# Attention blocks by halves of the queries, masks between evacuations, and two first counts of a group moved to VectorE

**Trace summary.** How to read it: one execution, slowest core, us unless ns; L and a number is a source line. 1 busy time by engine, 2 the same in 40 slices (tenths; PEclk the granted TensorE clock), 3 DMA queues, 4 the chain that set the end, 5 groups by cost and what they waited for, 6 DMA issues and landing times. The chain is left out here.

```text
span 6484.3 us, 106007 instructions
## 1 busy us (share of the span) xinstructions
PE 4868.0 (75%) x24652; PEld 2263.7 (35%) x24652; DVE 4920.3 (76%) x8051; ACT 5030.5 (78%) x8882; POOL 3425.4 (53%) x6900
## 2 busy tenths in 40 slices
PE   7875677777777787777777777677777777666888
PEld 4443222333332332323333333233333233224665
DVE  6664887888887877878878877788888788765665
ACT  3434987999988997989989989899989899862333
POOL 2222655666656665656656666566666566542221
PEclk9888888888888888888888888888988888888998
DMA  4342111111111111111111111111111111113332
GB/s 146 139 163 99 50 41 44 49 50 50 51 49 41 52 49 41 49 42 49 51 49 51 49 48 48 45 50 48 47 49 50 44 48 50 44 36 110 113 115 76
DMA packets 398215, 400.82 MB, mean 62 GB/s; under 512 B 206320, under 2 KB 273904, under 8 KB 397296
## 3 DMA queue, kind: packets, MB, share of 16 engines
q1 hardware_dynamic: 397296, 391.50, 19.3%
HBM read 288.36 MB, written 102.24 MB: 60 GB/s over the span
## 5 line engine op out<-in xcount | busy, mean ns | idle before, releaser
L946 ACT ACTIVATE sign_out<-Z,tneg 128x1024 bf16<-128x1024 f32 x3072 | 3511.0, 1145 | 261.0 <-DVE Z L1117 166.6
L1117 DVE TENSOR_SCALAR_CACHE_REDUCE Z<-ps_s,shift_in 128x1024 f32<-128x1024 f32 x1024 | 1298.2, 1280 | 606.4 <-PE ps_s L1235 535.4
L806 POOL TENSOR_SCALAR Y<-Z,y_scale,y_bias 128x1024 f32<-128x1024 f32 x1024 | 1385.7, 1360 | 224.9 <-issue 176.2
L969 ACT ACTIVATE PR<-ps_d 128x512 f32<-128x512 f32 x2048 | 1213.5, 593 | 333.1 <-PE ps_m L1268 189.1
L1252 PE MATMUL ps_d<-qa,ka 128*128 128x512 bf16 x2048 | 873.2, 426 | 755.5 <-DVE M L1107 622.5
L1268 PE MATMUL ps_m<-PR,v_in 128*64 128x512 f32 x4096 | 1150.0, 641 | 349.6 <-ACT PR L969 349.6
L1128 DVE MAX8 cand<-Y 128x8 f32<-128x1024 f32 x1024 | 1234.1, 1215 | 0.0
L1233 PE MATMUL ps_s<-ka,qa 128*128 128x512 bf16 x2048 | 886.1, 433 | 247.8 <-DVE Z L1117 163.7
L1123 DVE TENSOR_SCALAR Y<-Y 128x1024 int32<-128x1024 int32 x1024 | 786.9, 768 | 176.3 <-POOL Y L806 176.3
L1257 PEld LDWEIGHTS ps_d<-identb,M 128*128 128x128 bf16 x8192 | 708.8, 108 | 603.6 <-issue 210.2
L1257 PE MATMUL ps_d<-identb,M 128*128 128x128 bf16 x8192 | 886.3, 237 | 0.0
(11 more groups left out here) (173 smaller groups left out, 5380.0 us busy)
## 6 DMA issues: line engine op xcount, KB each, us to landing
qa<-q_parts SPq DMA_DIRECT2D x512, 128.0 KB
ka<-k_parts SPq DMA_DIRECT2D x256, 128.0 KB
ka<-k_parts SPq DMA_DIRECT2D x512, 64.0 KB
qb<-q_parts SPq DMA_DIRECT2D x256, 128.0 KB
kb<-k_parts SPq DMA_DIRECT2D x512, 64.0 KB
q_parts<-p_qp SPq DMA_DIRECT2D x16, 1536.0 KB, 5.2
k_parts<-p_kp SPq DMA_DIRECT2D x16, 1536.0 KB, 5.2
att<-oT SPq DMA_DIRECT2D x256, 66.0 KB
```

The lines of the kernel that those rows point to most:

```text
L806: nc.gpsimd.tensor_scalar(Y[t % YRING][:, :], zo[:, t, :], y_scale[:, t:t + 1], y_bias[:, t:t + 1], ALU.mult, ALU.add).then_inc(y_ready, 1)
L946: nc.scalar.activation(sign_out[t % 2][:, :], source[:, t, :], ACT.Sign, bias=at[:, t:t + 1], scale=BELOW, accum_out=acc[r][:, t:t + 1]).t ...
L969: nc.scalar.activation(PR[j % PRING][:, :], ps_d[j % DB][:, :], ACT.Exp, scale=SCALE).then_inc(exp_done, 1)
L1117: nc.vector.tensor_scalar(zn[:, t, :], ps_s[t % 2][:, :], shift_in[old][:, t:t + 1], None, ALU.add, ALU.max, accum_out=top[:, t:t + 1]).th ...
```

**Timings so far.**

| what | value |
|---|---|
| median of three runs | 6485.11 us |
| profiled execution, its span | 6486.04 us, 6484.3 us |
| busy share of the span: PE, DVE, ACT, POOL | 75%, 76%, 78%, 53% |
| busy in the stretch 3000 to 4000 us: PE, DVE, ACT, POOL | 769.81, 805.59, 911.16, 613.47 us |
| sign count of ScalarE (L946), 128x1024, x3072 | 3511.0 us, 1145 ns each |
| evacuation (L1117), 128x1024, x1024 | 1298.2 us, 1280 ns each |
| mask (L1107), 128x1024, x1024 | 700.7 us, 748 ns each |
| exponential (L969), 128x512, x2048 | 1213.5 us, 593 ns each |
| DVE's wait for the flag's input (L1016) in 3000 to 4000 us | 11.9 us in 26 waits |

**Task.**

```python
q = split_heads(x @ Wq + bq); k = split_heads(x @ Wk + bk); v = split_heads(x @ Wv + bv)
scores = jnp.einsum('bhnd,bhmd->bhnm', q, k) / jnp.sqrt(jnp.float32(hd))     # N = 1024, hd = 32
threshold = jax.lax.top_k(scores, N // 2)[0][..., -1:]
scores = jnp.where(scores < threshold, jnp.float32(-1000000000.0), scores)
out = jnp.einsum('bhnm,bhmd->bhnd', jax.nn.softmax(scores, axis=-1), v)
```

**Patch.** Four things change together. The 16 blocks of a group's output go by halves of the queries (all eight key tiles of the first 512 queries, then of the second), so that the first blocks need only the first four masks; products with v follow block by block instead of in pairs, and the ring PR of exponentials has 8 buffers instead of 4. VectorE interleaves masks and evacuations, with the flag between. Scores of later tiles stand elsewhere in TensorE's order. Of the eight first counts of a group VectorE does the last two, in the ranking loop, and GpSimd turns their counts into the form that Sign gives; ScalarE's loop of first counts has six turns, each with an exponential.

```diff
-        PRING = 4
+        PRING = 8
...
-        PAIRS = T
-        CNT = 3 * T
+
+        FA = 6
+        CNT = 2 * T + FA
...
+                    nc.gpsimd.tensor_scalar(guess[:, :], shift_in[old][:, :], 1.0, None, ALU.mult)
...
                     pool.wait_ge(counted, after_first(k))
+                    pool.wait_ge(counted_dve, (T - FA) * (k + 2))
                     pool.sem_inc(passed_pool, 1)
+
+                    nc.gpsimd.tensor_scalar(acc[0][:, FA:T], above[:, FA:T], 2.0, -float(N), ALU.mult, ALU.add)
+                    pool.drain()
...
                     if steady or k > 2 or j >= PRING:
-                        act.wait_ge(pv_done, PAIRS * g + (j - PRING) // 2 + 1)
+                        act.wait_ge(pv_done, BLK * g + j - PRING + 1)
...
-                for t in range(T):
+                for t in range(FA):
                     if do_a:
                         first(t)
-                    if do_d and t >= 1 and t < 7:
-                        exponent(t + 3)
+                    if do_d:
+                        exponent(t + 4)
...
                     for t in range(4):
                         drop(t)
+                if do_a:
+                    evacuate(0)
+                    evacuate(1)
                 if do_c:
                     dve.wait_ge(miss_ready, k)
                     reduce_flag().then_inc(flag_ready, 1)
-                if do_d:
-                    for t in range(4, T):
+                for t in range(4, 6):
+                    if do_d:
                         drop(t)
-                if do_a:
-                    for t in range(2):
-                        evacuate(t)
+                    if do_a:
+                        evacuate(t - 2)
...
                     dve.drain().then_inc(exact, 1)
-                if do_a:
-                    for t in range(2, 6):
-                        evacuate(t)
+                for t in range(6, T):
+                    if do_d:
+                        drop(t)
+                    if do_a:
+                        evacuate(t - 2)
+                def first(t):
...
+                    nc.vector.tensor_scalar(marks[:, :], zn[:, t, :], guess[:, t:t + 1], None, ALU.is_gt,
+                                            ALU.add, accum_out=above[:, t:t + 1]).then_inc(counted_dve, 1)
...
-                if do_c:
-                    for t in range(2, T):
+                for t in range(2, T):
+                    if do_c:
                         if t + 1 < T:
                             turn_y(t + 1)
                         rank(t)
+                    if do_a and FA <= t + 4 < T:
+                        first(t + 4)
...
-                    t, nh = j // NB, j % NB
+                    t, nh = j % T, j // T
...
-                for j in range(DB, BLK + DB):
-                    if do_a and j - DB < T - 2:
-                        scores(2 + j - DB)
-                    if do_d:
-                        if j < BLK:
-                            distance(j)
-                        if j >= DB + 1 and (j - DB) % NB == 1:
-                            products((j - DB) // NB)
+                    if do_d and j >= DB:
+                        product(j - DB)
+                    if do_a and j < DB - 1:
+                        scores(2 + j)
+                    if do_a and DB <= j < DB + 4:
+                        scores(4 + j - DB)
```

More of the change, by code:

```diff
@@ L601, in attend @@
         acc = [sb(f"acc{r}", [P, T]) for r in range(3)]
+        above, guess = sb("above", [P, T]), sb("guess", [P, T])
+        marks = sb("marks", [P, N], BF16)
         move, square, far = sb("move", [P, T]), sb("square", [P, T]), sb("far", [P, T])
@@ L651, in attend @@
         counted = sem("counted")
+        counted_dve = sem("counted_dve")
         p0_ready = sem("p0_ready")
@@ L711, in after_second @@
         def after_second(k):
-            return CNT * k + 2 * T
+            return CNT * k + FA + T
         def after_first(k):
-            return T if isinstance(k, int) and k < 0 else CNT * k + 3 * T
+            return FA if isinstance(k, int) and k < 0 else CNT * k + 2 * FA + T
         def after_third(k):
-            return CNT * k + (3 if isinstance(k, int) and k == GROUPS - 1 else 4) * T
+            return CNT * k + (FA if isinstance(k, int) and k == GROUPS - 1 else 2 * FA) + 2 * T
         @block.sync
@@ L754, in iteration @@
                     if steady or k - 3 >= 0:
-                        sp.wait_ge(pv_done, PAIRS * (k - 2))
+                        sp.wait_ge(pv_done, BLK * (k - 2))
                     load_d(k - 1, 1 - par)
@@ L952, in first @@
                     act.wait_ge(evac_done, T * (k + 1) + t + 1)
-                    sign(0, t, zn, tneg[old], after_first(k) - T + t)
+                    sign(0, t, zn, tneg[old], after_first(k) - FA + t)
                 def second(t):
@@ L972, in copy_product @@
                 def copy_product():
-                    act.wait_ge(pv_done, PAIRS * (g + 1))
+                    act.wait_ge(pv_done, BLK * (g + 1))
                     if steady or k >= 4:
@@ L1111, in evacuate @@
                     dve.wait_ge(s_done, T * (k + 1) + t + 1)
+                    if do_d:
+                        dve.wait_ge(m_ready, T * (k - 2) + t + 1)
                     if t == 0:
@@ L1181, in iteration @@
                     dve.drain().then_inc(exact, 1)
-                if do_a:
-                    for t in range(2, 6):
-                        evacuate(t)
+                for t in range(6, T):
+                    if do_d:
+                        drop(t)
+                    if do_a:
+                        evacuate(t - 2)
+                def first(t):
+                    if t == FA:
+                        dve.wait_ge(p0_ready, k + 2)
+                        if steady or k >= 0:
+                            dve.wait_ge(p1_ready, k + 1)
+                    dve.wait_ge(evac_done, T * (k + 1) + t + 1)
+                    wait(dve, counted_dve, (T - FA) * (k + 1) + t - FA)
+                    nc.vector.tensor_scalar(marks[:, :], zn[:, t, :], guess[:, t:t + 1], None, ALU.is_gt,
+                                            ALU.add, accum_out=above[:, t:t + 1]).then_inc(counted_dve, 1)
                 if do_c:
@@ L1245, in distance @@
                         pe.wait_ge(rows_loaded[par], turn(k, par, -2, 16 * AUGS) + 16 * AUGS)
-                    if j < NB:
+                    if t == 0:
                         pe.wait_ge(m_ready, T * g + T // NB * (nh + 1))
@@ L1260, in distance, with product @@
                     last.then_inc(d_done, 1)
-                def products(t):
-                    pe.wait_ge(exp_done, BLK * g + NB * (t + 1))
-                    if t == 0 and (steady or k > 2):
+                def product(j):
+                    t, nh = j % T, j // T
+                    pe.wait_ge(exp_done, BLK * g + j + 1)
+                    if j == 0 and (steady or k > 2):
                         pe.wait_ge(copied, g)
[L1267 to L1270, removed]
+                    nc.tensor.matmul(ps_m[nh * COLS:(nh + 1) * COLS, :], v_in[par][:, t, :], PR[j % PRING][:, :],
+                                     start=(t == 0), stop=(t == T - 1)).then_inc(pv_done, 1)
                 if do_a:
@@ L1274, in iteration @@
                     scores(1)
-                if do_d:
-                    for j in range(DB):
+                for j in range(BLK + DB):
+                    if do_d and j < BLK:
                         distance(j)
-                for j in range(DB, BLK + DB):
-                    if do_a and j - DB < T - 2:
-                        scores(2 + j - DB)
-                    if do_d:
-                        if j < BLK:
-                            distance(j)
-                        if j >= DB + 1 and (j - DB) % NB == 1:
-                            products((j - DB) // NB)
+                    if do_d and j >= DB:
[4 more added lines that the diff above has]
+                        scores(4 + j - DB)
             run(pe, iteration)
```

**Predicted.** The prediction took a ring of VectorE and GpSimd, not ScalarE, as the bound. Release +1.0, masks +0.9, less two waits of 0.46 us, net +1.0 us in 128 groups, less some overlap: 6600 us, 8 in 10 between 6390 and 6720.

**Effect.** Run time went up by 10.0%.

The changed kernel took 7133.45 us (median of 4 runs, 7128.03 to 7134.06) against 6486.27 us for the kernel before in the same comparison: a ratio of 1.0996, 95% interval 1.098 to 1.1013. It is 647 us slower, 5.06 us in each of 128 groups.

A forecast was written before the change was run, and what follows sets the result against it.

The forecast's parts named there:

- The ring of VectorE and GpSimd: VectorE's masks, evacuations and flag release GpSimd, whose seventh tile Y VectorE awaits before ranking; claimed to pace groups at 38.6 us.
- GpSimd's release: Between first mask and GpSimd's start: waits for six masks and four evacuations instead of eight and two, +1.0 us a group.
- two masks beside GpSimd's thresholds: The last two masks run while GpSimd starts its thresholds, slowing its 8-column operations: 2 x 0.45 = +0.9 us a group.
- two waits: Waits on the ring claimed to come off: for the flag, 0.46 us a group, and GpSimd's for ranks, 0.46 us.
- The case given for a faster kernel: ScalarE, 91% busy, paces the groups; its two signs a group come off whole, 293 us, giving 6190 us; faster: chance 0.27.

**Why the prediction was wrong.**

**The main cause.** 6600 us were predicted, slower by some 115 us, and 7133 us were measured: the direction was right and the size was not. The kernel lost 647 us chiefly because VectorE's instruction stream needs some 5 us to read the flag and jump over the exact search, and the changed order no longer covers that time. In the trace of the changed kernel the four reads start at 3390.7 us, the branch stands at 3392.7 us, and the next instruction behind it at 3395.5 us; VectorE pauses 3.83 us, and GpSimd, which waits for exactly this instruction, is released 13.48 us after the first mask instead of 9.60 us. With reading and search left out, the changed kernel took 6418 us and the old one 6200 us: 218 us apart instead of 647 us, so 429 us, two thirds, hang on the flag. The search itself hardly enters into that: it ran in 8 groups of either kernel, for some 19 us each in the changed one and 20 us in the old.

Before the change the stream came to the flag at 3322.2 us with masks and evacuations handed out until 3326.65 us, and all but some 0.7 us of the reading and the jump lay under them. After it the stream first stands at the wait for the scores of the fourth evacuation, whose last matmul ended at 3390.54 us. That it is this wait, and not a late flag, is shown by the run that reduced the flag ahead of the first two evacuations: the flag was there at 3323.54 us, it was read from 3329.2 us, and the kernel was slower still, at 7286.89 us.

Of the pause some 2.8 us are the jump over the search and some 1 us the reading. In the 8 groups whose flag was set the branch does not jump; the next instruction came 0.09 us behind it, and VectorE paused 1.08 us in one of them. In the 120 groups that jump it came 2.74 to 3.56 us behind. On such a jump the Trainium skill, "Runtime: NRT & Kernel Launch", section "Instruction fetch mechanics", says that a taken branch to code outside the window already fetched forces a fetch before execution goes on. The trace agrees: in each of the 120 groups an 8 KB packet of the kind "instruction" started 0.97 to 1.50 us behind the branch, and the run without the reading and the search had 464 packets in that queue instead of 723. Which engine a packet is for, the profile does not say.

**The ring of VectorE and GpSimd.** The prediction held that these two engines release each other in a ring that sets the pace of the groups, and that ScalarE does not. That held. The stretches of the ring in one group, in us; "picked" is GpSimd's first operation on the chosen candidates:

| from, to | before | after | before, no flag read | after, no flag read |
|---|---|---|---|---|
| first mask, GpSimd's release | 9.60 | 13.48 | 8.91 | 9.80 |
| release, fifth Y | 15.33 | 16.92 | 14.82 | 16.17 |
| fifth Y, seventh Y | 5.66 | 5.27 | 5.67 | 5.28 |
| seventh Y, picked | 7.27 | 7.23 | 7.28 | 7.23 |
| picked, next first mask | 0.72 | 0.72 | 0.72 | 0.73 |
| group | 38.58 | 43.62 | 37.40 | 39.21 |

In the kernel before, the fifth Y, the seventh Y and "picked" are the starts of these lines:

```profile
3108.94 2.80 POOL L806 TENSOR_SCALAR Y<-Z,y_scale,y_bias 128x1024 f32<-128x1024 f32 x2 [0.37 <-issue]
...
3114.60 2.88 POOL L806 TENSOR_SCALAR Y<-Z,y_scale,y_bias 128x1024 f32<-128x1024 f32 x2 [0.37 <-issue]
...
3121.87 0.20 POOL L927 TENSOR_TENSOR near_z<-near,unscale 128x8 f32<-128x8 f32 x1 [2.18 <-DVE near L1210]
```

The growth of 5.04 us a group makes 128 x 5.04 = 645 us, the whole of the measured loss.

**The step that failed.** The prediction added up, for each group, +1.0 us for GpSimd's release, +0.9 us for two masks beside GpSimd's thresholds and -0.92 us for two waits. What failed is the sum for the release: two evacuations for two masks, +1.0 us. It measured 13.48 - 9.60 = +3.88 us. The sum added up what VectorE computes and put at nothing what its instruction stream does between, though the old kernel's release 0.9 us behind the last evacuation was the end of a 5 us path that only just fitted. Without the flag the same step measured 9.80 - 8.91 = +0.89 us, near the forecast; the other 2.99 us are the reading and the jump, now uncovered.

**The masks beside GpSimd's thresholds**, forecast +0.9 us, were sized about right: GpSimd's two operations that met the two masks took 0.76 and 0.50 us against 0.23 and 0.20 us before, +0.83 us. The stretch from release to fifth Y grew by more, +1.59 us, and by +1.35 us without the flag read. The first two pairs of Y took 2.94 and 2.89 us instead of 2.38 and 2.39 us; VectorE turns the first tiles of Y beside them now, where it was evacuating scores before. That the turns are what slows them was not tried by itself. The Trainium skill, "SBUF — State Buffer", section "Who interferes with whom", has VectorE and GpSimd share a pair of ports, which a VectorE instruction in a two-port mode (a tensor_scalar such as the mask can enter one) or a GpSimd instruction holds to its end while the other is blocked. GpSimd's 8-column operation, which started 0.09 us behind the mask and ended at 3396.55 us, 0.09 us behind the mask's end, agrees.

**The waits forecast to come off**, 0.46 us a group of VectorE for the flag's input and 0.46 us of GpSimd for ranks: the first went. The second went too, but was smaller than read. The profile still puts 22 waits of 8.1/22 = 0.37 us down to ranks after the change, but GpSimd shows the same gap ahead of Y where the profile names no wait (25.3 us in 67 gaps, 0.38 us each). Beyond that gap the 12 waits before the change, 11.8 us in all, held some 7.4 us, 0.29 us a group.

The rest of the sum, then, was too small as well, but not by much: the groups of the two kernels without the reading differ by 39.21 - 37.40 = 1.81 us, 232 us in 128 groups, where the sum had 1.0 us.

**The case given for a faster kernel**, that ScalarE paces the groups and its two signs come off whole, did not come about: ScalarE's busy time from 3000 to 4000 us fell from 911.16 to 756.79 us, and it waits 5.8 us a group for the second guess, which GpSimd makes behind the same late release. The two counts moved to VectorE cost nothing in the changed kernel either, since VectorE waits for Y behind each of them, 3.60 us right behind the first and 0.52 us later behind the second.

**What was not foreseen and did not matter**: products with v took 2189.6 us instead of 1150.0 us. With a good third of their columns left out the time stayed at 7128.1 us.

**What to carry to other kernels.**

Where an engine reads a value and branches on it, the time of its instruction stream, from the read to the first instruction behind the branch, is a term of the chain; look whether enough work that waits for nothing has been handed to the engine ahead of it. A wait put in front of such a read holds the read as well, so an order that fills the engine's idle time can open a path that the idle time had covered. When an order is changed, ask of every wait what stands behind it in the same stream. Here the costly way through the branch was the common one, the jump; a code in which the common way falls through, or in which the flag is read ahead of the wait for scores, was not tried.

**What the runs showed of the hardware.**

- A read of one value of SBUF into a register of VectorE's sequencer took 309 to 525 ns, four and their sum 2.0 us (the group at 3390 us after the change).
- A branch that jumped over the search took 72 ns, and the next instruction started 2.8 us behind it (3.0 us in the kernel before); a branch of the same line that did not jump took 59 ns, and the next instruction started 0.09 us behind it.
- The sequencer runs ahead of VectorE: in the kernel before it read the flag from 3322.2 us, while VectorE had masks and evacuations to do until 3326.65 us. It did not run past the fourth evacuation's wait for scores: with the flag reduced early, at 3323.54 us, the reads still started at 3329.2 us, when that evacuation started.
- Matmuls of 64 columns to different halves of PSUM's partitions overlap: four records of products in pairs took 1.08 us, and two of the unpaired ones 1.07 us. In all, products in pairs took 1150.0 us, the same 4096 one block after another 2189.6 us.
